# Attention/FFN phase reordered: w2 accumulates behind w1, probabilities scaled on VectorE

**Profiler page.** One profiled execution on the slowest core, in us unless ns is written; L12 is line 12 of the kernel. 1 busy time (PEld: TensorE's weight loads), 2 busy tenths in 40 slices (PEclk: granted clock), 3 DMA queues, 4 the chain that ended last, 5 costly groups with the idle time before them and its releaser, 6 DMA issues. The chain is left out here.

```text
span 3534.3 us, 49312 instructions
## 1 busy us (share of the span) xinstructions
PE 2971.4 (84%) x18868; PEld 1341.0 (38%) x18868; DVE 2813.4 (80%) x2954; ACT 1938.4 (55%) x3475; POOL 2109.9 (60%) x1117
## 2 busy tenths in 40 slices
PE   5978788788788787887888579998888888888897
PEld 2222222222222222221222155555555566655564
DVE  3999999999999999999999856666666666666664
ACT  4776666667666766676664444444444444444443
POOL 3788988888989889898897422222232233332221
PEclk8999999999999999998996579999999999999999
DMA  3111121111111111111113310000000000000000
GB/s 139 60 38 58 37 66 42 37 54 51 45 57 45 57 45 39 57 47 50 51 40 102 115 60 25 25 25 25 25 19 25 19 13 24 25 25 25 25 8 13
DMA packets 92544, 153.63 MB, mean 43 GB/s; under 512 B 12001, under 2 KB 29025, under 8 KB 91874
## 3 DMA queue, kind: packets, MB, share of 16 engines
q1 hardware_dynamic: 92386, 151.54, 13.5%
HBM read 92.79 MB, written 58.72 MB: 43 GB/s over the span
## 5 line engine op out<-in xcount | busy, mean ns | idle before, releaser
L713 POOL TENSOR_TENSOR h<-h,c_rep 128x1024 f32<-128x1024 f32 x512 | 1199.6, 2357 | 251.0 <-ACT carry L527 250.9
L643 DVE TENSOR_TENSOR_SCAN h<-r_ps,carry,h 128x512 f32<-128x512 f32 x768 | 941.7, 1269 | 27.3 <-ACT r_ps L521 27.1
L521 ACT ACTIVATE r_ps<-r_ps,decay 128x512 f32<-128x512 f32 x1024 | 632.6, 657 | 330.2 <-PE r_ps L295 329.9
L630 DVE TENSOR_TENSOR h<-u_ps,b_rep 128x1024 f32<-128x1024 f32 x512 | 617.9, 1207 | 32.1 <-PE u_ps L306 31.1
L1462 POOL TENSOR_TENSOR units<-units 128x512 f32<-128x512 f32 x128 | 162.4, 1269 | 460.1 <-DVE units L1319 460.1
L306 PE MATMUL u_ps<-dtu,spread 32*128 32x512 f16 x2048 | 334.2, 406 | 109.9 <-DVE h L630 108.8
L295 PE MATMUL r_ps<-dt,spread 32*128 32x512 f16 x2048 | 331.6, 403 | 75.9 <-DVE h L643 63.5
L318 PE MATMUL y_ps<-h,gather 128*32 128x512 f32 x2048 | 302.7, 660 | 89.8 <-POOL h L713 88.7
L643 DVE TENSOR_TENSOR_SCAN h<-r_ps,zero,h 128x512 f32<-128x512 f32 x256 | 314.0, 1270 | 12.1 <-ACT r_ps L521 12.1
L40 PE MATMUL fps<-x,region 128*128 128x256 f16 x1024 | 292.8, 286 | 24.6 <-ACT units L1140 22.2
L42 PE MATMUL fps<-x,region 128*128 128x256 f16 x1024 | 292.3, 285 | 0.0
(11 more groups left out here) (219 smaller groups left out, 6036.7 us busy)
## 6 DMA issues: line engine op xcount, KB each, us to landing
u_t_dram<-u SPq DMA_DIRECT2D x16, 1024.0 KB, 4.8
z_t_dram<-zs SPq DMA_DIRECT2D x32, 512.0 KB, 2.9
uz<-u_t_dram SPq DMA_DIRECT2D x64, 256.0 KB, 3.8
uz<-z_t_dram SPq DMA_DIRECT2D x64, 256.0 KB, 4.4
y_t_dram<-y SPq DMA_DIRECT2D x64, 256.0 KB, 2.3
y_t<-y_t_dram SPq DMA_DIRECT2D x15, 1024.0 KB, 6.1
x_in<-dram_x SPq DMA_DIRECT2D x16, 512.0 KB, 3.5
result<-x SPq DMA_DIRECT2D x16, 512.0 KB, 3.1
```

Source lines behind the costliest of these rows:

```text
L521: nc.scalar.activation(bank, bank, ACT.Exp, scale=decay[:, col:col + 1]).then_inc(s_da, 1)
L630: nc.vector.tensor_tensor(h[:, g % H_GROUPS, o:o + 2, :], u_ps[:, :, :], b_rep[:, c % 2:c % 2 + 1, :].broadcast_to([P, 2, TS]), ALU.mult). ...
L643: nc.vector.tensor_tensor_scan(row, r_ps[:, 2 * (pair % 2) + o, :], row, start, ALU.mult, ALU.add)\
L713: nc.gpsimd.tensor_tensor(rows, rows, c_rep[:, c % 2:c % 2 + 1, :].broadcast_to([P, 2, TS]), ALU.mult)\
```

**Starting point.**

- median of 3 runs: 3525.56 us (3525.43 to 3526.0)
- the profiled execution: 3536.19 us, span 3534.3 us
- PE busy: 2971.4 us (84%)
- DVE busy: 2813.4 us (80%)
- POOL busy: 2109.9 us (60%)
- ACT busy: 1938.4 us (55%)

**Computes.**

```python
x = layernorm(x + scan_block(x))                     # ends in y @ W_out + b_out
# cross attention, 16 heads of 32, context of 77
scores = where(mask == 0, -1e9, q @ k.T / sqrt(32))
x = layernorm(x + (softmax(scores) @ v) @ wo.T + wo_b)
# feed-forward, 2048 hidden
hidden = x @ W1 + b1
imag   = w_imag * sin(theta + 0.1 * hidden)
q      = hidden + (cos(theta) * w_real + sin(theta) * w_imag) * imag * 0.1
x = layernorm(x + relu(q) @ W2 + b2)
```

**Change tried.** All of it lies in the attention/FFN phase. The w2 product of a unit is issued for both token tiles as soon as a few w1 units are through, and so alternates with w1, scores and transposed probabilities; w2 alone accumulates in the PSUM tile `nat`, while the output projection and wo use `sps`. The subtraction of the whole turns (8 of 128x512 per step) and the multiplication of the probabilities by the inverse sums (2 of 128x1232 per step) move from POOL to DVE. The mask becomes one minimum against a cap, in place of a multiplication and an addition. The statistics and normalization of wo and w2 move to the start of the next step, and the values are taken out of PSUM tile by tile. ACT's exps stand next to each other but for the evacuation of one unit.

```diff
--- before.py
+++ after.py
...
+            def second(b, n, tiles=range(NT)):
+
+                pe.wait_ge(s_actl, b * NU + n + 1)
+                for t in tiles:
+                    if n == 0:
+                        pe.wait_ge(s_r["w2"], b * NT)
+                    natural(nat[:, t, :], act16, w_2, NF, t, 2 * n, 2 * n + 2, s_nat["w2"])
+
+            def out_projection(c, t, k0, k1, back):
+                if k0 == 0:
+                    pe.wait_ge(s_yl, c + 1)
+                    if back:
+                        pe.wait_ge(s_r["wo"], (c - 1) * NT + t + 1)
+                natural(sps[:, t, :], y16, w_out, NJ, t, k0, k1, s_nat["outproj"])
...
+                    hidden(b, 3)
+                    pe.wait_ge(s_wlo, W2_SPLIT)
+                    second(b, 0)
                 if front:
                     pe.wait_ge(s_wlo, Q_O_SPLIT)
                     pe.wait_ge(s_x1l, c + 1)
@@ -1049,48 +1060,53 @@
                                                  [xa16[:, s, k, :] for s in range(2)], k == 0, k == KD - 1)
                         last.then_inc(s_qp, 1)
                 if back:
-                    hidden(b, 6)
+                    second(b, 1)
                 if front:
                     pe.wait_ge(s_q, (c + 1) * KD)
                     scores(c, 0, batch, (0, 1))
                 if back:
+                    hidden(b, 4)
+                if front:
+                    scores(c, 0, batch, (2, 3))
+                if back:
+                    second(b, 2)
+                if front:
+                    scores(c, 1, batch, (0, 1))
+                if back:
+                    hidden(b, 5)
+                if front:
+                    scores(c, 1, batch, (2, 3))
+                if back:
+                    second(b, 3)
+                    hidden(b, 6)
+                    second(b, 4)
                     hidden(b, 7)
                 if front:
-                    scores(c, 0, batch, (2, 3))
-                if back:
-                    pe.wait_ge(s_wlo, W2_SPLIT)
-                    if front:
-                        pe.wait_ge(s_r["outproj"], (c + 1) * NT)
-                    else:
-                        pe.wait_ge(s_r["wo"], c * NT)
-                    second(b, 0, 0, 3)
-                if front:
-                    scores(c, 1, batch, (0, 1))
-                if back:
-                    second(b, 0, 3, 5)
-                if front:
-                    scores(c, 1, batch, (2, 3))
-                if back:
-                    second(b, 0, 5, 8)
-                    second(b, 1, 0, 2)
-                for t in range(NT):
-                    for half in range(2):
-                        if front:
-                            probs_t(c, t, (2 * half, 2 * half + 1))
-                        if back:
-                            second(b, 1, 2 + 2 * t + half, 3 + 2 * t + half)
-                    if front:
-                        attend(c, t, batch)
-                if back:
-                    second(b, 1, 6, 8)
-                if front:
-                    pe.wait_ge(s_avl, c + 1)
+                    probs_t(c, 0, (0, 1))
+                if back:
+                    second(b, 5)
+                if front:
+                    probs_t(c, 0, (2, 3))
+                if back:
+                    second(b, 6, (0,))
+                if front:
+                    attend(c, 0, batch)
+                    probs_t(c, 1, (0, 1))
+                if back:
+                    second(b, 6, (1,))
+                if front:
+                    probs_t(c, 1, (2, 3))
+                if back:
+                    second(b, 7, (0,))
+                if front:
+                    attend(c, 1, batch)
+                if back:
+                    second(b, 7, (1,))
+                if front:
                     for t in range(NT):
-                        if back:
-                            pe.wait_ge(s_r["w2"], b * NT + t + 1)
-                        else:
-                            pe.wait_ge(s_r["outproj"], (c + 1) * NT)
-                        natural(xa16, w_o, KD, t, 0, KD, s_nat["wo"])
+                        pe.wait_ge(s_avl, c * NT + t + 1)
+                        pe.wait_ge(s_pt, c * 8 + 8)
+                        natural(sps[:, t, :], xa16, w_o, KD, t, 0, KD, s_nat["wo"])
...
                     y_high(c + 1)
-                for t in range(NT):
-                    if front:
-                        exps(c, t)
-                    if not back:
-                        weights_high(8 + t)
-                for t in range(NT):
-                    if front:
-                        probs_out(c, t)
-                    if not back and t == 0:
-                        weights_high(10)
-                if front:
-                    act.wait_ge(s_avp, (c + 1) * NT)
-                    act.wait_ge(s_qp, (c + 1) * KD)
-                    nc.scalar.activation(xa16[:, 0, :, :], tr[:, :, :], ACT.Copy).then_inc(s_av, 1)
+                if back:
+                    hid_out(b, 4)
+                    sine(b, 4)
+                    hid_out(b, 5)
+                    relu(b, 4)
+                if front:
+                    exps(c, 0)
+                if not back:
+                    weights_high(8)
+                if back:
+                    hid_out(b, 6)
+                if front:
+                    exps(c, 1)
+                if not back:
+                    weights_high(9)
+                if back:
+                    sine(b, 5)
+                    sine(b, 6)
+                    relu(b, 5)
+                    hid_out(b, 7)
+                    relu(b, 6)
+                if front:
+                    probs_out(c, 0, (0, 1))
+                if back:
+                    sine(b, 7)
+                if front:
+                    probs_out(c, 0, (2, 3))
+                if back:
+                    relu(b, 7)
+                if not back:
+                    weights_high(10)
+                if front:
+                    values_high(c, 0)
+                    probs_out(c, 1, (0, 1, 2, 3))
+                    values_high(c, 1)
                 if not back:
                     weights_high(11)
-                if back:
+                if back and not front:
                     deviation("w2", 2, b)
-                if front:
-                    deviation("wo", 1, c)
...
-            def whole_turns(b, n):
+            def fraction(b, n):
 
                 dve.wait_ge(s_h, b * NU + n + 1)
                 nc.vector.tensor_scalar(whole[:, n % 2, :, :], arg[:, n % 3, :, :], ROUND, ROUND, ALU.add, ALU.subtract)\
                     .then_inc(s_wh, 1)
+                dve.wait_ge(s_wh, b * NU + n + 1)
+                nc.vector.tensor_tensor(arg[:, n % 3, :, :], arg[:, n % 3, :, :], whole[:, n % 2, :, :], ALU.subtract)\
+                    .then_inc(s_fr, 1)
 
...
+                                            cap[:, t:t + 1, :].broadcast_to([P, HU, CTX]), ALU.min).then_inc(s_sc, 1)
+
+            def row_maximum(c, t):
                 dve.wait_ge(s_sc, c * 8 + (t + 1) * LANES)
-                nc.vector.tensor_tensor(pr[:, t, :, :], pr[:, t, :, :], fill[:, t:t + 1, :].broadcast_to([P, HEADS, CTX]),
-                                        ALU.add).then_inc(s_sma, 1)
-                dve.wait_ge(s_sma, base + 1)
                 nc.vector.tensor_reduce(smax[:, t, :], pr[:, t, :, :], AXIS_X, ALU.max).then_inc(s_sma, 1)
-                dve.wait_ge(s_sma, base + 2)
+
+            def less_maximum(c, t):
+                dve.wait_ge(s_sma, c * NT * 2 + 2 * t + 1)
                 nc.vector.tensor_tensor(pr[:, t, :, :], pr[:, t, :, :],
                                         smax[:, t, :].unsqueeze(2).broadcast_to([P, HEADS, CTX]), ALU.subtract)\
                     .then_inc(s_sma, 1)
@@ -1377,73 +1409,110 @@
                 nc.vector.tensor_reduce(ssum[:, t, :], pr[:, t, :, :], AXIS_X, ALU.add).then_inc(s_ss, 1)
                 dve.wait_ge(s_ss, c * NT + t + 1)
                 nc.vector.reciprocal(sinv[:, t, :], ssum[:, t, :]).then_inc(s_smb, 1)
-
+                dve.wait_ge(s_smb, c * NT + t + 1)
+                nc.vector.tensor_tensor(pr[:, t, :, :], pr[:, t, :, :],
+                                        sinv[:, t, :].unsqueeze(2).broadcast_to([P, HEADS, CTX]), ALU.mult).then_inc(s_pn, 1)
+
+
+            def values_low(c, t):
+                dve.wait_ge(s_av, c * NT + t + 1)
+                tokens = slice(t * P, (t + 1) * P)
+                nc.vector.tensor_tensor(xa16[:, 1, :, tokens], tr_of_tile[:, t, :, :], xa16[:, 0, :, tokens], ALU.subtract)\
+                    .then_inc(s_avl, 1)
+
+            def finish_output(b):
+                statistics("w2", 2, b, x3)
+                normalize("w2", 2, b, x3)
...
+                if back:
+                    statistics("wo", 1, b, x2)
+                    normalize("wo", 1, b, x2)
...
+                    fraction(b, 0)
+                    fraction(b, 1)
+                    mix(b, 0)
```

(175 more changed lines are left out.)

37 lines of the change are left out of this document (10 added, 27 removed).

**Outcome.** Faster: a run takes 3.0% less time than it did.

| | median us | runs |
|---|---|---|
| before | 3525.49 | 3525.31 to 3526.0 |
| after | 3421.29 | 3419.52 to 3422.64 |

The ratio is 0.9704 (95% interval 0.9687 to 0.9721).

A forecast was written before the change was run, and what follows sets the result against it. PE was taken to set the attention/FFN pace: 76 us matmuls plus 14 us idle and clock make 90 us a step against 92.2, 15 x 2 = 30 us less, so 3495 us, range 3435 to 3545.

The forecast's parts named there:

- What a step is made of: Attention/FFN step of 92.17 us: PE idles 9.3 us, slow clock costs about 6.5 us, some 76 us are matmuls at full clock.
- The wait at the scores and for the queries goes: Attention/FFN step: PE's existing waits at the scores and for the queries would disappear; no separate size given.
- POOL holds DVE up: Mixes on DVE average 994 ns, about half that without POOL beside them; 16 a step give back up to 8 us.
- DVE's load stays near 58 us a step: DVE, attention/FFN step: up to 8 us gained on mixes, 8.6 us paid for moved fractions and multiplications.
- PE waits 3 us at w2 of unit 0: New PE wait, about 3 us: w2 needs unit 0's whole chain only 4 us after the first normalization.
- 1 us at the transposes: PE's wait at the transposes in each attention/FFN step, 1 us, counted within 10 us of PE idle.
- PE waits 6 us at w2 of unit 5: New PE wait, about 6 us: 17.5 us of DVE softmax sums and multiplications against 11 us of PE work.
- The clock takes 4 us back after the long wait: PE's clock falls after the long wait at w2 of unit 5, costing some 4 us a step.
- The way to a slower kernel: Longer DVE run with POOL's bias additions holds low parts of units 5 to 7 3 us more: 3545 us; slower 0.22.

**Why the prediction had the right sign and a third of the size.**

The main cause: in the kernel before, DVE operations with two inputs in SBUF stood still while POOL worked, and PE stood behind them. The worst case was the subtraction of the softmax maximum, 4.45 us beside POOL's low part of y (y less its fp16 high part, one operation a step), 1.44 us without it. The change ends most of that: it takes the fractions (the subtraction of the whole turns) and the multiplications of the probabilities off POOL, and its order puts the low part of y where DVE reads PSUM or idles. By an estimate from the rows, the mixes (16 times 994 - 478 ns) and the two subtractions (4.45 + 1.89 - 2 x 1.43 us) held DVE up for 11.7 us a step before; 2.0 us remain, in one fraction. Shown by runs, against 3525.5 us for the kernel before: with that one POOL operation issued later and nothing else changed, 3464.9 us; with the fractions and multiplications moved to DVE and nothing else changed, 3473.6 us; with both and the old order of w2, 3400.8 us, 20 us below the change's 3421.3 us; and with the low part of y held back in the kernel after so that it meets DVE again, 3459.8 us.

The Trainium skill, "SBUF — State Buffer", section "SBUF: two separate sides", says that DVE and GpSimd share one pair of ports as an exclusive lock: a DVE instruction with two SBUF inputs and a GpSimd instruction that reads SBUF exclude one another, and whoever starts first keeps it for the whole instruction. The trace agrees: the subtraction ended 1.30 us after the POOL operation did. A one-input reduction that started while POOL was adding a bias, in the kernel after, took its usual 1.44 us:

```profile
2713.16 2.35 POOL L1522 TENSOR_TENSOR x_in<-x_in,rows 128x1024 f32<-128x1024 f32 x1
2714.83 1.44 DVE L1398 TENSOR_REDUCE smax<-pr 128x16 f32<-128x1232 f32 x1
```

And where DVE's multiplication had started 0.13 us earlier, it was the low part of y on POOL that took longer, 5.26 us in place of 4.07.

The step that failed is the size of PE's longest wait: 6 us a step at w2 of unit 5, where the kernel after shows 3.13 us, and with it the clock lost behind that wait, 4 us where it shows 1.7 us.

What was predicted, step by step:

- **What a step is made of** (9.3 us of PE idle, 6.5 us of slow clock, 76 us of matmuls): held. The matmuls are 77 us in the kernel after.
- **The wait at the scores and for the queries goes**: held. It was 4.8 + 1.9 us a step in the kernel before. No cause was given for it; with the low part of y issued later and nothing else changed, the 4.8 us fell to 1.5 us, so most of it was the held subtraction.
- **POOL holds DVE up** was seen for the mixes alone, 994 ns against half of that; they measured 478 ns. The subtraction of the maximum, 3167 ns on average, was not looked at in that light. Its 1.89 us came from one row, at 2708.28 us, where POOL's multiplication of the probabilities was still running (2705.56 + 3.31 = 2708.87 us). Free of POOL it takes 1.43 to 1.44 us, and so does the multiplication on DVE.
- **DVE's load stays near 58 us a step**: wrong. It is 477.51 / 9 = 53.1 us. Two terms were left out: the subtractions shorten by 3.5 us a step, and the two additions of 1.40 us that the mask's new form saves are 2.8 us.
- **PE waits 3 us at w2 of unit 0**, for the chain of unit 0: 2.96 us, and the size is in part luck. Up to 2.0 us of it come from the fraction of unit 1, held beside POOL's bias addition (2.73 us in place of 0.69), which the prediction did not have. **1 us at the transposes**: 0.46 us.
- **PE waits 6 us at w2 of unit 5** behind 17.5 us of DVE work: the wait was there and for that reason (one multiplication moved behind it took 1.44 us out of the run, the wait fell to 1.57 us and the kernel to 3389.5 us), but it was mis-sized: 3.13 us, behind 14.9 us of DVE work (2722.34 to 2737.28 us). Three operations at 1.89 in place of 1.43 us are 1.4 us of the difference; the rest is not traced to single operations. Of the five executions with that multiplication moved, the one traced took 3419.4 us; the four others took 3387 to 3392 us.
- **The clock takes 4 us back after the long wait**: mis-sized, 1.7 us.
- **The way to a slower kernel**, POOL's bias additions holding the low parts of units 5 to 7 back by 3 us more, did not come: in the step read, the addition nearest to that run of DVE work ends at 2713.16 + 2.35 = 2715.51 us, 7 us ahead of it. It was unit 1 that such an addition held.

The sum was 76 + 10 + 4 = 90 us a step; measured 77 + 6.6 + 1.7 = 85.3 us. The two mis-sized terms, idle (3.4 us) and clock (2.3 us), less 1 us of matmuls, make the 4.7 us a step, 70 us of 74 us in all.

What the new order of w2 is worth by itself stays open: no run has it without the new place of the low part of y. Nor was the mask's new form tried alone, nor the later normalizations. With the whole new order, but the fractions and multiplications left on POOL, the kernel took 3473.4 us. Beside a kernel with the old order, the engines moved and the low part of y out of the way, the change is 20 us slower, and with one multiplication moved in it 11 us faster.

**What to carry to other kernels.**

Before DVE's rows are taken as its speed, look at what POOL does at the same time: an operation whose mean is twice its shortest (here the mixes, 994 against 470 ns) may be waiting, and that wait is in its duration, not in the idle column. Ask of each POOL operation off the critical path which DVE operation it lies beside; here one POOL operation issued later was worth 60.6 us, over half of what the whole change was worth. The kernel after has such a place left, POOL's bias addition to x1 beside a fraction. And take a duration for a sum only from a row where no POOL operation overlaps it.

**What the runs showed of the hardware that was not expected.**

- A DVE operation with one SBUF input can be held as well: the whole turns (128x512 f32, a scalar added and subtracted) took 3.12 us beside POOL's low part of y, 0.42 us alone. Two readings of scores (one input in PSUM) in the kernel after took 0.99 us beside the same operation at 2709.53 us, and 0.99 us with POOL idle at 2722.34 us. The Trainium skill, "SBUF — State Buffer", section "Who interferes with whom", lists `tensor_scalar` among the operations that can enter a two-port mode and then contend, and says that on trn2 a reduction never does; both agree with the rows.
- Shorter waits and a faster step are two things. Three kernels have the same step of 88.8 us and yet idle PE for 6.9, 8.3 and 8.2 us of it: the one with only the engines moved, the one with only the order moved, and the kernel after with the low part of y held back. Nine steps of each:

```profile
2484.53:3283.44 798.91, 736.62 (x5257) 492.42 (x5256) 542.26 (x829) 349.49 (x649) 112.77 (x36) 0.94 0.08 25
2475.22:3273.99 798.77, 724.09 (x5261) 475.63 (x5259) 484.69 (x729) 366.81 (x666) 253.40 (x126) 0.96 0.08 25
2466.75:3265.49 798.74, 724.99 (x5258) 483.82 (x5257) 521.35 (x820) 362.94 (x666) 101.67 (x37) 0.96 0.08 25
```

- The same is seen in the kernel after with one multiplication moved. In its profiled execution PE idled 5.0 us a step in place of 6.6, yet the step took the same 85.33 us, as the granted clock was 0.96 in place of 0.98. The half-speed stretch had moved to the matmuls after the 2.96 us wait at w2 of unit 0 (0.43 us apart), where the kernel after keeps full clock (0.22 us apart). Nine steps:

```profile
2457.87:3225.84 767.97, 722.61 (x5261) 476.43 (x5259) 475.13 (x819) 363.55 (x666) 100.10 (x36) 0.96 0.09 26
```

- In the kernel before, PE's wait of 4.81 us ahead of the scores was followed by matmuls 0.43 us apart (starts 2704.10 and 2704.52), which is the 1.2 GHz level, until they went back to 0.22 us (2709.31 and 2709.53), the 2.4 GHz level:

```profile
2700.41 2.93 PE L985 MATMUL sps<-k_t,q_t 32*128 32x77 f32 x16 [4.81 <-DVE pr L1357]
2704.10 0.63 PE L42 MATMUL nat<-region,act 128*128 128x512 f16 x1
2704.52 0.63 PE L40 MATMUL nat<-region,act 128*128 128x512 f16 x1
2709.31 0.38 PE L40 MATMUL nat<-region,act 128*128 128x512 f16 x1
2709.53 0.38 PE L41 MATMUL nat<-region,act 128*128 128x512 f16 x1
```

  The Trainium skill, "TensorE: Matmul & The Clock Gate", section "Part 1: The HAM clock gate", says that activity releases the throttle, and that idle time brings it back. That agrees with these rows.
